# A cosine-attention block with a routed feed-forward: shorter reciprocal square roots and one mask addition behind each normalisation on GpSimd

## The diff under test

Three things are changed. `rsqrt` begins with one instruction in the place of two: where it shifted the bits of v right by one and subtracted them from a constant, a `tensor_scalar` now multiplies the bits, read as an integer, by -0.5 and adds the constant. The square in each round becomes a `scalar_tensor_tensor` (y times 1.0 times y) in the place of a `tensor_tensor`. On GpSimd the four mask additions of a step, one of which stood behind norm_p(0) and three behind norm_p(1), now stand one behind each of the four normalisations; those of chunks 0, 1 and 2 are made one step later, in the step of the chunk 3 of the same batch. `CHAIN` goes from 11 to 10.

```diff
-    CHAIN = 11
+    CHAIN = 10
...
                 norm_p(2, 3)
+                add_mask(0, 1)
                 norm_p(3, 3)
+                add_mask(1, 1)
                 norm_p(0, 2)
-                add_mask(0, 0)
+                add_mask(2, 1)
                 norm_p(1, 2)
                 add_mask(3, 1)
-                add_mask(2, 0)
-                add_mask(1, 0)
...
             def rsqrt(y, v, tmp, own):
 
-                n = v.shape[1]
-                own(nc.vector.tensor_tensor(tmp.bitcast(I32), v.bitcast(I32), ints[:, 0, 0:1].to_broadcast([P, n]),
-                                            ALU.logical_shift_right))
-                own(nc.vector.tensor_tensor(y.bitcast(I32), ints[:, 1, 0:1].to_broadcast([P, n]), tmp.bitcast(I32), ALU.subtract))
+                own(nc.vector.tensor_scalar(y.bitcast(I32), v.bitcast(I32), -0.5, float(RSQRT_MAGIC), ALU.mult, ALU.add))
                 for k in range(3):
-                    own(nc.vector.tensor_tensor(tmp, y, y, ALU.mult))
+                    own(nc.vector.scalar_tensor_tensor(tmp, y, 1.0, y, ALU.mult, ALU.mult))
                     own(nc.vector.scalar_tensor_tensor(tmp, tmp, -0.5, v, ALU.mult, ALU.mult))
                     last = nc.vector.scalar_tensor_tensor(y, tmp, 1.5, y, ALU.add, ALU.mult)
```

## What the kernel has to compute

```python
# x (16, 128, 128); 16 heads of 64; one key/value head, plus one null key and value
xn = ln(x, g_norm);  q = xn @ Wq;  k, v = split(xn @ Wkv)
q = l2norm(q) * q_scale;  k = l2norm(k) * k_scale        # with the null key in front
sim = 8 * q @ k.T + rel_pos_bias + causal + key mask     # 16 batches, 16 heads, 128 x 129
attn = softmax(sim);  y = ln((attn @ v) @ Wout, g_out)
# feed-forward on y: one shared expert and, for each row, the best 2 of 7 routed experts
logits = y @ wr.T + rb;  scores, idx = top_k(softmax(logits), 2);  scores /= scores.sum(-1)
out = x + shared(y) + sum_e w_e * expert_e(y)            # silu(y g.T) * (y u.T) @ d.T
```

## Where the time went without the edit

| what | value |
|---|---|
| device time, median of 3 runs | 446.87 us (445.18 to 447.41) |
| device time of the profiled execution | 445.31 us |
| its span | 443.3 us |
| PE, PEld busy | 346.9 us (78%), 297.6 us (67%) |
| DVE busy | 332.2 us (75%) |
| ACT busy | 275.9 us (62%) |
| POOL busy | 229.5 us (52%) |

### Profiler output for the unedited kernel

One profiled execution on the slowest core, in us unless ns is written; L12 is line 12 of the kernel. 1 busy time (PEld: TensorE's weight loads), 2 busy tenths in 40 slices (PEclk: granted clock), 3 DMA queues, 4 the chain that ended last, 5 costly groups with the idle time before them and its releaser, 6 DMA issues.

```text
span 443.3 us, 10259 instructions
## 1 busy us (share of the span) xinstructions
PE 346.9 (78%) x2925; PEld 297.6 (67%) x2926; DVE 332.2 (75%) x1202; ACT 275.9 (62%) x922; POOL 229.5 (52%) x256
## 2 busy tenths in 40 slices
PE   0286754888888899888887658957687999999991
PEld 0285644667677677766775537846687999999981
DVE  2848496899999999999999995766853555555545
ACT  1384672988888988888886555443542444444540
POOL 5035924667667777666765332267760344444430
PEclk9998895999999999999999988676998999999997
DMA  6817399960000000000000000011111112221118
GB/s 181 242 34 205 104 202 201 190 105 1 1 2 1 2 2 1 1 2 1 2 3 0 2 1 1 2 36 54 50 56 39 55 53 61 51 61 54 45 29 260
DMA packets 39480, 26.56 MB, mean 60 GB/s; under 512 B 4464, under 2 KB 37130, under 8 KB 39438
## 3 DMA queue, kind: packets, MB, share of 16 engines
q1 hardware_dynamic: 34256, 20.60, 21.4%
q0 software_dynamic: 2240, 4.23, 2.8%
q10 hardware_dynamic: 2942, 1.21, 1.1%
HBM read 12.89 MB, written 13.54 MB: 60 GB/s over the span
## 4 chain that ended last, share of the span: by engine, by line
PE 39%; DVE 36%; issue 8%; POOL 7%; DMA 4%; ACT 4%; SPq 1%; DVEq 0%; ACTq 0%; POOLq 0%
PE bank L1228 31%; PE bank L1225 9%; DVE p_space L1038 7%; POOL sent_rows L550 7%; DVE norm_in L840 5%; DVE rn L838 4%; DVE low L1042 3%; DVE norm_in L841 2%; DVE rn L842 2%; DVE oT_space L1050 2%; DMA q_space<-in_L_cond_g_dram 1%; DVE biasm_space L1180 1%; DMA bias<-result_rows 1%; DVE norm_in L836 1%; DVE stat L840 1%
## 5 line engine op out<-in xcount | busy, mean ns | idle before, releaser
L708 ACT ACTIVATE p_space<-p_space,low 128x129 f32<-128x129 f32 x256 | 99.4, 395 | 26.7 <-DVE low L1042 26.7
L515 POOL TENSOR_TENSOR p_space<-p_space,inv 128x516 f32<-128x516 f32 x64 | 67.0, 1047 | 92.9 <-DVE inv L1058 92.9
L1038 DVE SCALAR_TENSOR_TENSOR p_space<-bank,rn,biasm_space 128x129 f32<-128x129 f32 x256 | 71.3, 342 | 5.1 <-PE bank L1228 4.7
L506 POOL TENSOR_TENSOR biasm_space<-bias,madd 128x516 f32<-128x516 f32 x64 | 74.7, 1189 | 0.1
L556 POOL DMA_INDIRECT result_rows<-oT_space,dest_ring x38 | 37.5, 987 | 60.4 <-DVE dest_ring L1194 60.4
L792 ACT ACTIVATE biasm_space<-bank 128x384 f32<-128x384 f32 x54 | 26.5, 491 | 57.7 <-PE bank L1225 57.6
L1228 PE MATMUL bank<-wo_sb,oT_space 128*128 128x128 f32 x256 | 36.1, 300 | 19.7 <-DVE rn L842 19.0
L708 ACT ACTIVATION_READ_ACCUMULATOR p_space<-p_space,low 128x1 f32 x256 | 49.3, 192 | 0.0
L1228 PEld LDWEIGHTS bank<-wo_sb,oT_space 128*128 128x128 f32 x256 | 33.7, 212 | 22.5 <-issue 22.5
L1228 PE MATMUL bank<-DT,biasm_space 128*128 (+1 forms) x324 | 45.8, 278 | 1.2 <-ACT biasm_space L792 1.2
L1042 DVE TENSOR_REDUCE low<-p_space 128x4 f32<-128x516 f32 x64 | 44.2, 691 | 2.2
(11 more groups left out here) (221 smaller groups left out, 726.1 us busy)
## 6 DMA issues: line engine op xcount, KB each, us to landing
sent_rows<-fill_row SPq DMA_DIRECT2D x2, 1950.0 KB, 24.5
sent_rows<-fill_row SPq DMA_DIRECT2D x2, 1885.0 KB, 20.8
q_space<-sent_rows SPq DMA_DIRECT2D x38, 65.0 KB, 1.9
xs<-in_x_dram SPq DMA_DIRECT2D x4, 256.0 KB, 6.0
bias<-bias_rows SPq DMA_DIRECT2D x1, 1024.0 KB, 5.9
xn<-result_rows SPq DMA_DIRECT2D x4, 256.0 KB, 4.3
bias<-result_rows SPq DMA_DIRECT2D x4, 256.0 KB, 5.0
out_dram<-xs SPq DMA_DIRECT2D x4, 256.0 KB, 2.6
```

Source lines behind the costliest of these rows:

```text
L506: nc.gpsimd.tensor_tensor(biasm[:, b % 2, heads, :], bias[:, heads, :], madd[:, b:b + 1, :].to_broadcast([P, HC, KEYS]), ALU.add).then_inc ...
L515: nc.gpsimd.tensor_tensor(v, v, spread(inv[:, b % 2, heads], KEYS), ALU.mult).then_inc(p_normed, 1)
L708: last = nc.scalar.activation(v, v, ACT.Exp, bias=low[:, b % 2, h:h + 1], accum_out=den[:, b % 2, h:h + 1])
L1038: last = nc.vector.scalar_tensor_tensor(Pb[:, q, h, :], src, rn[:, q, h:h + 1], biasm[:, q, h, :], ALU.mult, ALU.add)
```

## Measured

The edit saved 5.7% of the run time.

The changed kernel takes 421.31 us (median of 4 runs, 420.84 to 422.12), the kernel before 447.14 beside it (4 runs, 445.18 to 448.33). The ratio is 0.9428, 95% interval 0.9391 to 0.9466. The forecast was 425.0, its range 421 to 431, and rival A's own range 422 to 429: the measured time lies 0.3 us inside the lower edge, in the case of 420 to 422 that had a chance of 0.04. The medians are 25.8 us apart where the forecast had 21.9. The profiled execution took 421.38 us with a span of 419.3, against 445.31 and 443.3: 24.0 us of span are gone where the sum had 21.4. In the kernel after, the lines of the root and all behind it have moved up by 3: L840 is now L837, L842 is L839, L1228 is L1225.

What follows compares the result with a forecast made beforehand. VectorE was taken to set the step, its root held by GpSimd's masks, with TensorE close behind. Gains 0.5 + 3.2 + 14.7 + 3.7 - 0.9 + 0.2 = 21.4 us gave 423.9 to 425.5, stated as 425.0, range 421 to 431.

Steps and rivals of the forecast that it cites:

- rival A: Main case: root freed of mask holds in steady steps, TensorE becomes the bound; 425 us, range 422 to 429, chance 0.76.
- the case of 420 to 422: More gain than the main case gives, through handing over for nothing or a better clock; chance 0.04.
- Links: One instruction fewer in each root's serial chain on VectorE: 0.21 us saved per root that isn't held.
- The root and the last mask: Steady step: root meets the last mask's tail on GpSimd for 0 to 0.2 us instead of 2 x 0.94.
- Rivals B and C: Whole holds of the root by masks stay: one a step, 430 us, chance 0.14; or both, 443 us, chance 0.04.
- VectorE's step: VectorE's own time per steady step: 12.76 - 1.88 - 0.21 + 0.2 = 10.9 us.
- The steady step: Steps 3 to 13: TensorE's floor of 11.34 us and 0.1 hand-over make 11.45, a gain of 1.3 us a step.
- VectorE would idle for TensorE at the third chunk: Sign of being right: in a steady step VectorE waits for TensorE's scores at L1038, from 10.9 to 11.35 us.
- The steps to the first projection: First-stage roots gain 0.5 us; steps 0 and 1 gain 1.1 and 2.1 from fewer holds and a shorter chain.
- Steps 13 to 15: VectorE still sets these: two query roots save 4.2 us, y's root is held once more (+0.9); net gain 3.7.
- Step 15 and behind: Eight scalings meet one more mask, +0.9 us; step 16's y root 0.2 less; behind that unchanged, 0.
- rival E: Clock: a slower stretch, granted clock 0.88 from 246.9 us on, could begin elsewhere; 1.5 us either way.

Runs made afterwards that it cites:

- Experiment 1: Kernel before with only the new root, masks left in their old order: 442.47 us, ratio 0.9884.
- 2: Kernel before with only the new order of the masks, old root kept: 424.34 us, ratio 0.9496.
- 8: Kernel before with the work value of the query root in PSUM instead of SBUF: 435.55 us in one run.
- experiment 9: Kernel before with each mask addition split into two instructions of 128x258: 445.79 us in one run, against 444.89 for the kernel before.
- 6: Changed kernel with two Newton rounds in every root, the third left out: 414.79 us, ratio 0.9279.
- 10: Changed kernel without the product of the null key's probabilities with the null value on TensorE: 421.06 us in one run.
- experiment 3: Changed kernel with the square as tensor_tensor again: 420.39 us, ratio 0.9399.
- experiment 7: Changed kernel with a fourth Newton round in every root: 430.01 us, ratio 0.9627.
- Experiment 4: Changed kernel with the inversion of chunk 2 moved behind the y root and y scalings in VectorE's order: 415.56 us, ratio 0.9299.

## Afterwards

### Why the prediction was right, and where it was off

**The mechanism** held. Experiment 1 shows that the holds go with the masks' time and not with the form of the root's instructions, 2 that moving the masks alone removes them, 8 that an instruction of the root with two inputs isn't held when one of them lies in PSUM, 9 that a hold lasts as long as the rest of the GpSimd instruction. Rival A's mechanism is what happened: TensorE sets the steady step (experiments 6 and 10), and VectorE the long ones. Its size is not A's: 421.3 lies below A's own range of 422 to 429, in the case with a chance of 0.04 that named "handing over for nothing". That the time is still inside the whole range owes something to errors that cancel: the steady steps gave 3.4 us more than the sum, the total 2.6 more.

**Links.** Forecast 0.21 us each, measured 12.76 - 12.56 = 0.20 in experiment 1. The Trainium skill (VectorE: DVE Perf Modes, The TRN2 errata) has 58 cycles plus one a value for such an instruction, by which 16 values would take some 77 ns, an estimate. The trace does not agree with it: 0.17 to 0.18 us busy and 0.21 with the gap. The same section of the Trainium skill notes a fixed part of about 150 cycles as measured; the estimate by that is 173 ns with 16 values at 0.96 GHz, and with that the trace agrees.

**The new first instruction.** Taken as 0.18 us, and held like the rest: 0.18 at 193.95, and 1.06 at 207.28 where a normalisation ran.

**The square's new form.** Forecast nothing, measured nothing (experiment 3).

**The root and the last mask.** Forecast an overlap of 0 to 0.2 us. In the steady step the mask ends 0.06 us before the root's first read of SBUF, but VectorE waits in that step: its third chunk starts 4.48 us behind its first (200.60 and 196.12) and 4.14 in experiment 7, where it doesn't wait. At VectorE's own pace the overlap is 0.23 us, as in experiment 7, and it costs 0.08 us and no whole mask. So a margin missed by 0.2 us was no risk of a whole hold. Rivals B and C, whole holds that stay, did not come.

**VectorE's step.** Forecast 10.9 us, measured 10.74 by experiment 7, of which 0.08 is the overlap that the forecast had at 0.2. Without the overlap the forecast is 10.67 and the measurement 10.66.

**The steady step is the term that was mis-sized.** The prediction has it so: "TensorE needs 205.60 to 216.94, 11.34 us, without a gap", plus "I add 0.1", makes 11.45. Measured is 11.095 in the mean of ten, 0.355 less. In the stretch that is 3.4 us, by the second row of the table, where the sum reckoned the gain from the waits. Both parts were wrong. The hand-over cost nothing: TensorE is busy for 11.09 of 11.09. And the floor was read from rows of a step with a wait in it. From the projection to the last queries it took 205.60 to 215.88, 10.28 us; after the change 196.72 to 206.92, 10.20. From there I added the whole 1.06 us of the query matmuls up to their modelled end; the next projection starts 0.89 us after them, at 207.81. The first difference, 0.08, is the projection's own: its rows show 2.02 us and 1.86 to the next group where it had been waited for, 1.95 and 1.78 where it had not. The second is 0.17: the end of a group of matmuls in the trace is later than the moment at which the next can begin. Together 0.25. It follows that the wait of 1.43 us understated TensorE's idle time, which was 12.76 - 11.09 = 1.67. This also shows in the busy times, 11.33 against 11.09 for the same work. ScalarE's floor of 11.34 was too high in the same way: it was made from the listed idle time, and in the step after it fits into 11.09 with 10.92 busy. The sign that VectorE would idle for TensorE at the third chunk came otherwise: what it waits for there is ScalarE. The invert ahead of that chunk starts at 200.38, as the exponentials of its chunk are summed at 200.35 (200.13 and 0.22 us of L708), and with two rounds the trace names that wait 9 times between 100 and 200 us, up to 0.5 us.

**The steps to the first projection.** Forecast 4.98, measured 4.85, which is closer than the spread of that row allows: luck in part. The first stage gave 0 in the place of 0.5, as the root of step 0 starts no earlier (50.78 against 50.76), and with a start that wanders by 2.3 us over the traces no run can show those 0.5. Behind that start the sum had 4.5 us and the traces 4.87. Step 0's root takes 50.78 to 55.12, 4.34 us in the place of 5.82: 1.48 where 1.1 was forecast. It has two whole holds instead of three, and the part of a hold on its first instruction is 0.37 us shorter (0.36 us in the place of 0.73), since the masks began 0.36 us earlier, at 46.68 in the place of 47.04. Step 1's root takes 4.19 us in the place of 6.23: 2.04 for 2.1.

**Steps 13 to 15.** Forecast 3.7, measured 3.26. The holds on y came as forecast: the root of y takes 4.0 in the place of 3.25 us, +0.75, and its two held instructions stand above. Experiment 4 is the proof, since it takes them away by order alone. The sign that some of TensorE's wait for the last root instruction would be left in steps 14 and 15 did not come: the kernel after has none. TensorE waits there for the scores that VectorE works on (L1035) instead, four times and 5.0 us in the two long steps.

**Step 15 and behind.** The scalings take 3.74 in the place of 2.84, +0.90 as forecast. But the stretch to the first row sent gained 0.42 where it was to lose 0.7. The granted clock of that stretch was 0.80 before and 0.88 after. One projection in it ran in 1.95 us where it had taken 2.44, and the router's sixteen matmuls in 1.99 where they had taken 2.49. Together that is about 1.0 of the 1.1 us by which the stretch did better than the sum, argued from the rows and not shown by a run. The feed-forward stage took 1.3 us longer with nothing changed in its code but the root; over the twelve traces it takes 151.1 to 154.4 us, so these 1.3 us are no effect of the change that could be told from the scatter. Both are the size of rival E's 1.5 us.

### What to carry to other kernels

When tiny VectorE instructions of one kind take very unlike times, lay the timeline of GpSimd beside them: here each ended with a GpSimd instruction. The cure was the order of GpSimd's work, with the chain of small instructions in its idle time and its due work (here the normalisations) behind no more than one instruction that can wait. A link taken from a chain was worth its 0.21 us only in stretches that this engine sets; work out which these are first. The floor of the next engine is read from a step in which it did not wait, as start to start of its groups: modelled ends and the rows of a group that was waited for made it 0.25 us too long in 11.1.

### What the runs showed of the hardware

A `tensor_scalar` with a single SBUF input and its output in SBUF is held as well: 1.06 us against 0.17 on 128x8 integers (207.28 in the kernel after, 208.08 in experiment 4), and eight scalings of 128x128 take 3.74 us beside GpSimd and 2.14 without. A reciprocal of 128x4 from SBUF to SBUF is not (0.17 to 0.18 us whether a mask runs or not), nor is the maximum over 128x516 values from SBUF (L1039, 691 to 692 ns in all 64). So the opcode counts for something, and what the held and the free one-input instructions differ in wasn't tested. VectorE gets through between two GpSimd instructions that follow each other without a pause, one instruction each time, and the one behind it meets the next GpSimd instruction: the earlier trace rows, and the five 0.6 us apart in experiment 9. The hold on VectorE never showed as a longer GpSimd instruction: all 64 masks of the kernel before took 1.18 to 1.20 us and all 64 normalisations 1.04 to 1.06, with VectorE held behind them or not.
